# Moving two 256x256 products into a gather-paced pass, and loading constant rows inside other stages

## The chip, the cores and the metric

The kernel runs on one core of a Trainium2 chip. The metric is the device time of one execution in microseconds; the value given for a kernel is the median of several executions. The profile is one execution recorded by the hardware profiler. Engines: PE is TensorE (PEld its weight loads), DVE is VectorE, ACT is ScalarE, POOL is GpSimd, SP is SyncE; SPq, PEq and so on are their instruction queues.

## The reference

The program is four graph layers, each followed by a feed-forward layer, on 3125 nodes of 256 features and 50000 edges. Each part adds its result to x. The change is mostly in the third graph layer (`L2_gnn`). What it computes, as the kernel sees it:

```python
h = layernorm(x)
for step in range(3):
    h = channel_mix(h @ fc_w[step].T + fc_b[step], ch_w[step])   # 4 channels of 64
    h = relu(norm_in * segment_sum(edge_weight * (norm_out * h)[src], dst) + ch_b[step])
    x = x + h @ mlp_w[:, step * 256:(step + 1) * 256].T          # this step's share of the MLP
x = x + mlp_b
```

The MLP over the three concatenated results is computed as three products, one for each step, each added to the node features. All of it is in float32.

## The kernel before

The node features stay in SBUF as `C.X` (128 partitions, 25 tiles of nodes, 256 features). The program is a row of stages. Each is a `phase` with one block; within it the five engines run their own instruction streams and meet at semaphores. When a phase ends, its semaphores are cleared and all engines meet at a barrier (line 68), so no stage overlaps the next.

One step of the third graph layer runs these stages:

- `turn` loads the table of the last step's result (`conv`) or normalises `C.X`, transposes its 25 tiles on PE, and ACT copies them to `xT` in SBUF.
- `add_product` (line 2069; at steps 1 and 2, and once more behind the loop with a bias) multiplies `xT` by one 256x256 block of the MLP's weights. For each tile ACT copies its piece of `xT` to `x` (line 2105), PE runs two float32 matmuls (line 2096; the trace shows four records), and DVE adds the result to `C.X` (line 2119). SP loads the weights at the start (line 2083), and PE waits for them. At step 1 it multiplies the result of step 0, and so on.
- `channel_mix` (line 1995) runs the step's two small products on `xT` and writes the table `mixed`. DVE clears `mix` first (line 2057), then SP loads the weights (lines 2015 to 2019).
- `load_rows` (line 1459) is a stage that only loads: SP issues the DMAs of constant rows, broadcast to 128 partitions (line 1474), and waits until they have landed.
- `weight_rows` (line 580) is the weighted pass. The edges lie sorted, two slots a row, in 221 rows of 128 partitions. For each row POOL gathers two tiles of 128 source rows by indirect DMA (line 598) into a ring of 12 rows, ACT scales each by its edge weight (line 610) into 4 buffers, PE sums the two through matmuls with the identity (line 621) into 4 PSUM banks, DVE carries the running sum on (`state`, line 634) in 6 buffers, and SP stores each state (line 643).
- `join_runs` gathers the ends of the runs (line 1101), adds what crosses partitions, and scales, biases (line 1255) and stores the result.

`load_rows` is also called once in the first graph layer and once before the routing pass of the third feed-forward layer (each ahead of `project`, two rows), and once in the fourth graph layer ahead of `turn` and `project` (seven loads). `project` (line 1349) multiplies `xT` by one or more weights; SP loads these first (line 1381), and PE and DVE wait for all its loads (`loads`) before their first matmul and copy (lines 1421 and 1451).

## Time and profile before

| | us |
|---|---|
| median of 3 runs | 9969.61 (9965.11 to 9973.52) |
| the profiled execution | 9978.9 |
| its span | 9977.2 |

Busy share of the span: PE 57%, PEld 44%, DVE 53%, POOL 50%, ACT 31%. The mean granted TensorE clock is 0.72 of full speed. How to read the rows further below: a timeline gives start, duration, engine, line, operation, output and inputs, the number of instructions merged (x), and in brackets the engine's idle time before it with what ended it. Instructions of one kind that follow closely are merged to one line, whose duration spans them all. Starts are microseconds from the span's start.

### The profile page before, as it was taken

Reading aid. Unit: us, or ns where it says so; the run is one execution under the profiler, and the core shown is the slowest. Engines: PE = TensorE matmul, PEld = TensorE weight load, DVE = VectorE, ACT = ScalarE, POOL = GpSimd, SP = SyncE. Lnnn points to the kernel's source line nnn. Section 1 sums busy time; section 2 is a strip of 40 time slices with the busy share of each in tenths; the row PEclk is TensorE's granted clock in tenths of the full one; section 3 lists DMA queues with packets and bytes.
Section 4 is the critical chain, followed back from the end, with each engine's and each line's share of the span. In section 5 each row is a group of like instructions: output and inputs, shape, how many; then the busy total and the mean of one; then the engine's idle time right before and its main releaser. Section 6 shows DMA issues by size and latency. Waiting matters only on the chain. (4 is left out here: it accounts for less than half of the span.)

```text
span 9977.2 us, 106040 instructions
## 1 busy us (share of the span) xinstructions
PE 5730.5 (57%) x22765; PEld 4380.7 (44%) x22765; DVE 5329.3 (53%) x14872; ACT 3112.7 (31%) x9213; POOL 4957.9 (50%) x5076
## 2 busy tenths in 40 slices
PE   1333664835527776766763234786777755555496
PEld 1332443734417444434433223675666644333385
DVE  8664664558773112112126534457777766777432
ACT  1002881210003332332321036334666632333121
POOL 0775773157600774774773757204544534776201
PEclk9998776967758667667665555797878876555698
DMA  1322652545400553553551101005666643554254
GB/s 58 51 49 59 160 157 83 182 112 159 137 17 29 157 157 116 158 153 121 158 150 51 39 13 13 19 30 175 188 185 187 188 132 101 135 136 128 91 182 147
DMA packets 754698, 1138.38 MB, mean 114 GB/s; under 512 B 179239, under 2 KB 569051, under 8 KB 753851
## 3 DMA queue, kind: packets, MB, share of 16 engines
q0 software_dynamic: 245568, 612.79, 23.5%
q1 hardware_dynamic: 508666, 520.67, 16.3%
q8 instruction: 138, 2.26, 0.1%
q14 instruction: 326, 2.66, 0.1%
HBM read 798.04 MB, written 334.92 MB: 114 GB/s over the span
## 5 line engine op out<-in xcount | busy, mean ns | idle before, releaser
L598 POOL DMA_INDIRECT G<-l_mixed,src_main x1326 | 1255.9, 947 | 843.5 <-POOLq L68 440.3
L621 PE MATMUL psum<-weighed,ident 128*128 128x256 f32 x2652 | 1192.7, 597 | 513.8 <-ACT weighed L610 510.1
L716 PE MATMUL psum<-weighed,ident 128*128 128x260 f32 (+2 forms) x2380 | 850.8, 515 | 767.3 <-DVE state L781 340.8
L931 PE MATMUL psum_s<-weighed,ident 128*128 128x258 f32 (+1 forms) x2652 | 986.5, 527 | 440.4 <-ACT weighed L883 437.0
L621 PEld LDWEIGHTS psum<-weighed,ident 128*128 128x128 f32 x2652 | 680.1, 283 | 1024.8 <-ACT weighed L610 929.8
L716 PEld LDWEIGHTS psum<-weighed,ident 128*128 128x128 f32 x2380 | 605.9, 289 | 1011.9 <-issue 388.5
L634 DVE SCALAR_TENSOR_TENSOR state<-state,cont_main,psum 128x256 f32<-128x256 f32 x660 | 316.9, 480 | 1336.1 <-PE psum L621 1336.1
L848 POOL DMA_INDIRECT G<-l_left,src_main x884 | 855.0, 967 | 269.4 <-issue 269.4
L684 POOL DMA_INDIRECT G<-l_source,src_main x884 | 839.0, 949 | 281.3 <-issue 238.9
L931 PEld LDWEIGHTS psum_s<-weighed,ident 128*128 128x128 f32 x2652 | 657.5, 266 | 703.5 <-ACT weighed L883 596.7
L610 ACT ACTIVATE weighed<-G,weight_main 128x256 f32<-128x256 f32 x1326 | 600.9, 500 | 1103.7 <-DMA G<-l_mixed,src_main 1103.7
L844 POOL DMA_INDIRECT T<-l_right,tgt_main x442 | 434.2, 982 | 914.7 <-ACT weighed L883 457.2
L883 ACT ACTIVATE weighed<-G,weighed 128x128 f32<-128x128 f32 (+1 forms) x2210 | 736.0, 410 | 12.1
L705 ACT ACTIVATE weighed<-G,weighed 128x64 f32<-128x64 f32 (+1 forms) x2992 | 665.2, 312 | 10.2
L450 POOL DMA_INDIRECT records_main<-rec,place x392 | 401.6, 1024 | 373.6 <-DVE rec L423 251.1
L859 ACT ACTIVATE minus_t<-T 128x512 f32<-128x512 f32 (+1 forms) x442 | 218.3, 494 | 917.7 <-DMA G<-l_left,src_main 660.5
L1006 DVE SCALAR_TENSOR_TENSOR state<-state,fade,psum_s 128x129 f32<-128x129 f32 (+1 forms) x1100 | 353.5, 371 | 256.7 <-PE psum_s L931 200.8
L920 PE MATMUL psum_e<-row,turned 128*128 128x1 f32 x1768 | 283.6, 282 | 350.7 <-DVE bent L966 336.4
L1837 POOL DMA_INDIRECT got<-expert_y,place x100 | 94.8, 948 | 755.6 <-DMA expert_y<-yr 725.7
L920 PEld LDWEIGHTS psum_e<-row,turned 128*128 128x128 f32 x1768 | 286.4, 241 | 415.2 <-issue 390.5
L954 DVE TENSOR_TENSOR larger<-G,minus_t 128x1024 f32<-128x1024 f32 (+1 forms) x442 | 419.7, 950 | 59.6 <-ACT minus_t L859 36.9
L431 PE MATMUL psum<-offset_main,hot_t 128*128 x784 | 177.9, 389 | 360.0 <-DVE hot_t L402 360.0
(419 smaller groups left out, 11861.4 us busy)
## 6 DMA issues: line engine op xcount, KB each, us to landing
run<-state SPq DMA_DIRECT2D x663, 128.0 KB, 1.9
run<-state SPq DMA_DIRECT2D x442, 129.0 KB
w1s<-in_L_ffn_w SPq DMA_DIRECT2D x32, 1024.0 KB, 7.5
w2s<-in_L_ffn_w SPq DMA_DIRECT2D x32, 1024.0 KB, 5.9
run<-state SPq DMA_DIRECT2D x221, 132.0 KB, 1.8
run<-state SPq DMA_DIRECT2D x221, 130.0 KB, 2.7
run<-state SPq DMA_DIRECT2D x221, 128.5 KB
rows_i<-in_dst_rows SPq DMA_DIRECT2D x56, 448.0 KB, 5.0
```

Source lines behind the costliest of these rows:

```text
L598: pool.indirect_dma_start(out=G[:, r % RING, k, :], out_offset=None, in_=e.source, in_offset=bass.IndirectOffsetOnAxis(ap=g.src[:, r * K + ...
L610: last = act.activation(weighed[:, r % WR, k, :], G[:, r % RING, k, :], ACT.Copy, scale=g.weight[:, r, k:k + 1])
L621: last = pe.matmul(psum[:, r % WR, 0:F], C.ident[:], weighed[:, r % WR, k, :], start=(k == 0), stop=(k == K - 1))
L684: pool.indirect_dma_start(out=G[:, r % RING, k, :], out_offset=None, in_=e.source, in_offset=bass.IndirectOffsetOnAxis(ap=g.src[:, r * K + ...
L705: last = act.activation(weighed[:, r % WR, k, mine], G[:, r % RING, k, mine], ACT.Copy, scale=weighed[:, r % WR, k, F + h:F + h + 1])
L716: last = pe.matmul(psum[:, r % PB, 0:W], C.ident[:], weighed[:, r % WR, k, :], start=(k == 0), stop=(k == K - 1))
L844: pool.indirect_dma_start(out=T[:, r % RING, :], out_offset=None, in_=e.target, in_offset=bass.IndirectOffsetOnAxis(ap=g.tgt[:, r:r + 1], ...
L848: pool.indirect_dma_start(out=G[:, r % RING, k, :], out_offset=None, in_=e.source, in_offset=bass.IndirectOffsetOnAxis(ap=g.src[:, r * K + ...
L883: last = act.activation(weighed[:, r % WR, k, at:at + f], G[:, r % RING, k, at:at + f], ACT.Copy, scale=weighed[:, r % WR, k, at + f:at + ...
L920: last = pe.matmul(psum_e[:, at:at + 1], turned[:, r % 2, h, k, :], att_cols[:, HD + h:HD + h + 1], start=True, stop=True)
L931: last = pe.matmul(psum_s[:, r % 2, part, 0:w], C.ident[:], weighed[:, r % WR, k, part * w:(part + 1) * w], start=(k == 0), stop=(k == K - 1))
L954: v.tensor_tensor(larger[:, r % 2].rearrange("p k (h f) -> p k h f", h=H), G[:, r % RING].rearrange("p k (h g) -> p k h g", h=H)[:, :, :, ...
```

## The change

It has three parts. `weight_rows` takes an optional product: in the second and third step, PE multiplies one tile of `xT` by the MLP's block behind the matmuls of rows 20, 28, ... 212, DVE adds it to `C.X` behind the state of two rows later, and SP loads the weights at the start. `xT` feeds PE directly; there is no copy to `x`. Both `add_product` stages inside the loop are gone; the one behind it stays. `weight_rows` also takes loads, and the bias row of each step is loaded by it; its SP waits for that at its end. And `project` takes `also`, loads that it issues behind its weights and counts in what PE and DVE wait for; the other three `load_rows` stages are replaced by it. `load_rows` is removed.

```diff
--- before.py
+++ after.py
@@ -577,7 +577,7 @@
         return wide(ap, 2, each) if self.inner == "h" else wide(ap, 3, each)
 
 
-def weight_rows(nc, C, e, run_rows, last_state):
+def weight_rows(nc, C, e, run_rows, last_state, loads, product):
 
     g, F, K, R = e.graph, e.feats, SLOTS, e.graph.R
     RING, WR, SR = 12, 4, 6
@@ -588,6 +588,16 @@
         psum = ph.ps("psum", [P, WR, 512])
         gathered, stored = ph.sem_ring("gathered", RING), ph.sem_ring("stored", SR)
         weighed_made, summed, state_made = ph.sem("weighed_made"), ph.sem("summed"), ph.sem("state_made")
+        rows_loaded = ph.sem("rows_loaded")
+        if product is not None:
+            xT, weight = product
+            w = ph.sb("w", [P, DC, D])
+            psum_w = ph.ps("psum_w", [P, 2, 512])
+            w_loaded, multiplied, added = ph.sem("w_loaded"), ph.sem("multiplied"), ph.sem("added")
+
+        def tile_at(r):
+            return (r - 20) // 8 if product is not None and r >= 20 and (r - 20) % 8 == 0 and (r - 20) // 8 < NT else None
+
         with nc.Block() as block:
             @block.gpsimd
             def _(pool):
@@ -621,6 +631,15 @@
                         last = pe.matmul(psum[:, r % WR, 0:F], C.ident[:], weighed[:, r % WR, k, :],
                                          start=(k == 0), stop=(k == K - 1))
                     last.then_inc(summed, 1)
+                    t = tile_at(r)
+                    if t is not None:
+                        pe.wait_ge(w_loaded, 16)
+                        if t >= 2:
+                            pe.wait_ge(added, t - 1)
+                        for k in range(DC):
+                            last = pe.matmul(psum_w[:, t % 2, 0:D], xT[:, k, t * P:(t + 1) * P], w[:, k, :],
+                                             start=(k == 0), stop=(k == DC - 1))
+                        last.then_inc(multiplied, 1)
 
             @block.vector
             def _(v):
@@ -633,16 +652,25 @@
                     else:
                         v.scalar_tensor_tensor(state[:, r % SR, :], state[:, (r - 1) % SR, :], g.cont[:, r:r + 1],
                                                psum[:, r % WR, 0:F], ALU.mult, ALU.add).then_inc(state_made, 1)
+                    t = tile_at(r - 2)
+                    if t is not None:
+                        v.wait_ge(multiplied, t + 1)
+                        v.tensor_tensor(C.X[:, t, :], C.X[:, t, :], psum_w[:, t % 2, 0:D], ALU.add).then_inc(added, 1)
                     v.drain()
                 v.tensor_copy(last_state[:], state[:, (R - 1) % SR, :])
 
             @block.sync
             def _(sp):
+                if product is not None:
+                    sp.dma_start(w[:], weight.rearrange("(k p) c -> p k c", p=P)).then_inc(w_loaded, 16)
+                for to, of in loads:
+                    sp.dma_start(to, of).then_inc(rows_loaded, 16)
                 for r in range(R):
                     sp.wait_ge(state_made, r + 1)
                     sp.dma_start(run_rows[:, r, :], state[:, r % SR, :]).then_inc(stored[r % SR], 16)
                 for s in range(SR):
                     sp.wait_ge(stored[s], 16 * ((R - s + SR - 1) // SR))
+                sp.wait_ge(rows_loaded, 16 * len(loads))
 
 
 def sum_rows(nc, C, e, run_rows, last_state, top):
@@ -1035,7 +1063,7 @@
                     sp.wait_ge(stored[s], 16 * NP_ * ((R - s + SR - 1) // SR))
 
 
-def edge_pass(nc, C, e, finish, att=None):
+def edge_pass(nc, C, e, finish, att=None, loads=(), product=None):
 
     g, F, H = e.graph, e.feats, e.heads
     R = g.R
@@ -1052,7 +1080,7 @@
         last_state = keep("last_state", [P, W])
         top = keep("top", [P, R + 1, H])
         if e.score == "weight":
-            weight_rows(nc, C, e, run_rows[0], last_state)
+            weight_rows(nc, C, e, run_rows[0], last_state, loads, product)
         elif e.score == "sum":
             sum_rows(nc, C, e, run_rows[0], last_state, top)
         else:
@@ -1346,7 +1374,7 @@
                         last.then_inc(taken, 1)
 
 
-def project(nc, C, xT, jobs, cols, K=D, extra=0, at_ends=None, heads=None):
+def project(nc, C, xT, jobs, cols, K=D, extra=0, at_ends=None, heads=None, also=()):
 
 
     KB, J = K // P, len(jobs)
@@ -1366,7 +1394,7 @@
             graph, ends_table, ends_at, ends_n = at_ends
             zeros = ph.sb("zeros", [P, graph.R * ends_n])
             zero_made, zero_sent, ends_sent = ph.sem("zero_made"), ph.sem("zero_sent"), ph.sem("ends_sent")
-        loads = sum(16 * (1 + (job[1] is not None)) for job in jobs)
+        loads = sum(16 * (1 + (job[1] is not None)) for job in jobs) + 16 * len(also)
 
         def spot(i, j):
             return slice((j % 2) * GRP, (j % 2 + 1) * GRP) if J > 1 else bass.ds(i * GRP, GRP)
@@ -1381,6 +1409,8 @@
                     sp.dma_start(w[:, j], weight.rearrange("(k p) c -> p k c", p=P)).then_inc(loaded, 16)
                     if bias is not None:
                         sp.dma_start(b[:, j], bias.broadcast_to([P, cols])).then_inc(loaded, 16)
+                for to, of in also:
+                    sp.dma_start(to, of).then_inc(loaded, 16)
                 if at_ends is not None:
                     sp.wait_ge(zero_made, 1)
                     sp.dma_start(ends_table.rearrange("(p r) h -> p (r h)", p=P), zeros[:]).then_inc(zero_sent, 16)
@@ -1454,25 +1484,6 @@
                             post(v, rows[:, spot(i, j), :], scratch)
                             v.drain()
                         v.sem_inc(ready, 1)
-
-
-def load_rows(nc, pairs, scales=()):
-
-    with phase(nc) as ph:
-        loaded = ph.sem("loaded")
-        with nc.Block() as block:
-            @block.vector
-            def _(v):
-                if scales:
-                    v.wait_ge(loaded, 16 * len(pairs))
-                for row, factor in scales:
-                    v.tensor_scalar(row, row, factor, None, ALU.mult)
-
-            @block.sync
-            def _(sp):
-                for to, of in pairs:
-                    sp.dma_start(to, of).then_inc(loaded, 16)
-                sp.wait_ge(loaded, 16 * len(pairs))
 
 
 def pick_top(v, scratch, score, chosen, E, K):
@@ -2285,7 +2296,7 @@
         source, target = dram("l0_source", (NP, D + 4)), dram("l0_target", (NP, 4))
         ends = dram("l0_target_ends", (P * main.R, 4))
         with turned() as xT, rows((P, 2, D)) as (att,):
-            load_rows(nc, [(att[:, k, :], a["L0_gnn_att"][k:k + 1, :].broadcast_to([P, D])) for k in range(2)])
+            att_rows = [(att[:, k, :], a["L0_gnn_att"][k:k + 1, :].broadcast_to([P, D])) for k in range(2)]
 
             def scores(v, r, scratch):
                 for k in range(2):
@@ -2296,7 +2307,7 @@
                     v.drain()
 
             project(nc, C, xT, [(a["L0_gnn_W"], None, scores, [(source, 0, D + 4), (target, D + 4, 4)])], D, extra=8,
-                    at_ends=(main, ends, D + 4, 4))
+                    at_ends=(main, ends, D + 4, 4), also=att_rows)
         edge_pass(nc, C, Pass(main, source, target, D, D + 4, 4, 0.01, "sum", "f", main.is_edge, dead=-1000.0,
                               target_ends=ends),
                   ToNodes(C))
@@ -2335,15 +2346,13 @@
 
         mixed, conv = dram("l2_mixed", (NP, D)), dram("l2_conv", (NP, D))
         for step in range(3):
-            with (turned() if step == 0 else turned(table=conv, norm=False)) as xT:
-                if step:
-                    add_product(nc, C, xT, a["L2_gnn_mlp_w"][(step - 1) * D:step * D, :])
+            with (turned() if step == 0 else turned(table=conv, norm=False)) as xT, rows((P, D)) as (bias,):
                 channel_mix(nc, C, xT, a["L2_gnn_fc_w"][step], a["L2_gnn_fc_b"][:, step * DC:(step + 1) * DC],
                             a["L2_gnn_ch_w"][step], main.norm_out, mixed)
-            with rows((P, D)) as (bias,):
-                load_rows(nc, [(bias[:], a["L2_gnn_ch_b"][step:step + 1, :].broadcast_to([P, D]))])
                 edge_pass(nc, C, Pass(main, mixed, None, D, D, 1, None, "weight", "f", None),
-                          ToTable(conv, D, bias=bias, scale=main.norm_in))
+                          ToTable(conv, D, bias=bias, scale=main.norm_in),
+                          loads=[(bias[:], a["L2_gnn_ch_b"][step:step + 1, :].broadcast_to([P, D]))],
+                          product=(xT, a["L2_gnn_mlp_w"][(step - 1) * D:step * D, :]) if step else None)
         with turned(table=conv, norm=False) as xT:
             add_product(nc, C, xT, a["L2_gnn_mlp_w"][2 * D:3 * D, :], bias=a["L2_gnn_mlp_b"])
         if layers == 5:
@@ -2358,7 +2367,7 @@
             ends = dram("l2_target_ends", (P * route.R, 4))
             with split_features() as parts:
                 with turned(parts=parts) as xT, rows((P, 2, 16)) as (att,):
-                    load_rows(nc, [(att[:, k, :], a["L2_ffn_att"][k:k + 1, :].broadcast_to([P, 16])) for k in range(2)])
+                    att_rows = [(att[:, k, :], a["L2_ffn_att"][k:k + 1, :].broadcast_to([P, 16])) for k in range(2)]
 
                     def scores(v, r, scratch):
                         for k in range(2):
@@ -2369,7 +2378,7 @@
                             v.drain()
 
                     project(nc, C, xT, [(a["L2_ffn_W_gat"], None, scores, [(source, 0, 20), (target, 20, 4)])], 16, extra=8,
-                            at_ends=(route, ends, 20, 4))
+                            at_ends=(route, ends, 20, 4), also=att_rows)
                 edge_pass(nc, C, Pass(route, source, target, 16, 20, 4, 0.2, "sum", "f", route.is_any,
                                        target_ends=ends),
                           ToTable(agg, 16, raw=True))
@@ -2401,15 +2410,15 @@
             return scores
 
         with rows((P, 2 * D), (P, D), (P, 2 * D), (P, D), (P, 2 * DC)) as (att1, att2, bias1, bias2, cols1):
-            load_rows(nc, [(att1[:, k * D:(k + 1) * D], a["L3_gnn_a1"][k:k + 1].broadcast_to([P, D])) for k in range(2)]
+            att_rows = ([(att1[:, k * D:(k + 1) * D], a["L3_gnn_a1"][k:k + 1].broadcast_to([P, D])) for k in range(2)]
                       + [(bias1[:, k * D:(k + 1) * D], a["L3_gnn_b1"][k:k + 1].broadcast_to([P, D])) for k in range(2)]
                       + [(att2[:], a["L3_gnn_a2"].broadcast_to([P, D])), (bias2[:], a["L3_gnn_b2"].broadcast_to([P, D])),
-                         (cols1[:], a["L3_gnn_a1_cols"])])
+                            (cols1[:], a["L3_gnn_a1_cols"])])
             with turned() as xT:
                 project(nc, C, xT, [(a[f"L3_gnn_{name}"][:, k * D:(k + 1) * D], None,
                                      linear_part(att1[:, k * D:(k + 1) * D], 2, slope if side == 0 else 1.0),
                                      [(pairs[side][:, k * (D + 2):(k + 1) * (D + 2)], 0, D + 2)])
-                                    for side, name in enumerate(("W1l", "W1r")) for k in range(2)], D, extra=2, heads=2)
+                                    for side, name in enumerate(("W1l", "W1r")) for k in range(2)], D, extra=2, heads=2, also=att_rows)
             both = Pass(main, pairs[0], pairs[1], 2 * D, 2 * D + 4, 4, slope, "att", "b", main.is_any)
             both.parts = [Pass(main, None, None, D, D + 2, 2, slope, "att", "b", main.is_any) for k in range(2)]
             edge_pass(nc, C, both, [ToTable(hidden[:, k * D:(k + 1) * D], D, bias=bias1[:, k * D:(k + 1) * D])
```

## Rows read from the trace of the kernel before

**Rows 1.** The page: the span, the engines' busy times, and the weighted pass's gather.

```profile
span 9977.2 us, 106040 instructions
PE 5730.5 (57%) x22765; PEld 4380.7 (44%) x22765; DVE 5329.3 (53%) x14872; ACT 3112.7 (31%) x9213; POOL 4957.9 (50%) x5076
...
L598 POOL DMA_INDIRECT G<-l_mixed,src_main x1326 | 1255.9, 947 | 843.5 <-POOLq L68 440.3
```

**Rows 2.** The timeline inside the first weighted pass.

```profile
3232.71 0.95 POOL L598 DMA_INDIRECT G<-l_mixed,src_main  x1 [0.30 <-issue]
3232.91 1.36 PEld L621 LDWEIGHTS psum<-weighed,ident 128*128 128x128 f32 x4 [1.18 <-ACT weighed L610]
3232.91 2.08 PE L621 MATMUL psum<-weighed,ident 128*128 128x256 f32 x4 [0.46 <-ACT weighed L610]
...
3237.70 1.13 PE L621 MATMUL psum<-weighed,ident 128*128 128x256 f32 x4 [0.60 <-ACT weighed L610]
```

**Rows 3.** Second pass: us; busy (count) of PE, PEld, DVE, ACT, POOL; clock; DMA; GB/s.

```profile
3924.00:4479.00 555.00, 394.05 (x877) 224.13 (x878) 105.10 (x219) 199.40 (x440) 418.65 (x442) 0.64 0.53 156
```

**Rows 4.** The timeline of add_product in the second step, and channel_mix's first instruction.

```profile
3844.43 0.37 SPq L2083 DMA_DIRECT2D w<-in_L_gnn_mlp_w  x1
...
3847.74 23.51 PE L2096 MATMUL psum<-w,x 128*128 128x256 f32 x100 [5.18 <-DMA w<-in_L_gnn_mlp_w]
...
3872.75 0.27 DVE L2057 MEMSET mix<- 128x256 f32 x1 [0.83 <-PEq L68]
```

**Rows 5.** The timeline: channel_mix's start, load_rows and the pass's start; second step's load_rows.

```profile
3165.11 0.27 DVE L2057 MEMSET mix<- 128x256 f32 x1 [3.22 <-PEq L68]
...
3213.24 0.36 SPq L1474 DMA_DIRECT2D row<-in_L_gnn_ch_b  x1
3217.65 0.98 POOL L598 DMA_INDIRECT G<-l_mixed,src_main  x1 [225.39 <-POOLq L68]
...
3920.34 0.36 SPq L1474 DMA_DIRECT2D row<-in_L_gnn_ch_b  x1
```

**Rows 6.** The timeline in join_runs: DVE beside POOL's gathers.

```profile
3788.39 1.49 DVE L1195 TENSOR_TENSOR got<-got,banks 128x1280 f32<-128x1280 f32 x1 [5.26 <-DMA got<-run,end_row_main]
3789.27 0.95 POOL L1101 DMA_INDIRECT got<-run,end_row_main  x1 [0.30 <-issue]
3789.98 1.49 DVE L1252 TENSOR_TENSOR got<-got,norm_in_main 128x1280 f32<-128x1280 f32 x1
...
3790.52 1.77 POOL L1101 DMA_INDIRECT got<-run,end_row_main  x1 [0.30 <-issue]
```

**Rows 7.** Line 68, SP's release behind the first step's load_rows: ns, start.

```profile
L68 SPq EVENT_SEMAPHORE  x1: 17/17/17, 3216.9 to 3216.9; - x1
```

**Rows 8.** The timeline at the other load_rows stages and behind them.

```profile
862.85 0.82 SPq L1474 DMA_DIRECT2D row<-in_L_gnn_att  x2
867.01 0.38 SPq L1381 DMA_DIRECT2D w<-in_L_gnn_W  x1
...
870.24 11.09 PE L1421 MATMUL psum<-w,x 128*128 128x256 f32 x40 [9.22 <-DMA w<-in_L_gnn_W]
...
5818.70 0.81 SPq L1474 DMA_DIRECT2D row<-in_L_ffn_att  x2
5823.25 0.38 SPq L1381 DMA_DIRECT2D w<-in_L_ffn_W_gat  x1
...
5825.55 10.82 PE L1421 MATMUL psum<-w,x 128*128 128x16 f32 x50 [16.66 <-ACT x L1430]
...
6646.66 0.83 SPq L1474 DMA_DIRECT2D row<-in_L_gnn_a  x2
...
6653.34 1.75 DVE L1297 BATCH_NORM_STATS2 stats<-node_features 128x6 f32 x5 [7.85 <-PEq L68]
...
6682.37 0.97 SPq L1381 DMA_DIRECT2D w<-in_L_gnn_W1r  x2
...
6687.65 10.54 PE L1421 MATMUL psum<-w,x 128*128 128x256 f32 x40 [8.07 <-DMA w<-in_L_gnn_W1r]
```

## The prediction

> **What bounds the kernel now.** I read the page first: one core, a span of 9977.2 us, and no engine busy for more than 57% of it [rows 1]. No single engine sets the end. The program is a row of stages, each closed by a barrier of all engines, so what an edit is worth is read between two barriers. The costliest group is the gather of the weighted pass, 1326 indirect DMAs of 947 ns on POOL, that is 442 in each of three passes [rows 1]. The timeline inside one pass [rows 2] shows what sets its pace: a gather takes 0.95 us and its issue 0.30, so one begins every 1.25 us, and two make a row, so a row takes 2.50 us. In the same row PE has one group of four matmul records: 2.08 us long in some rows, 1.13 us in others [rows 2]. The two lengths are its two clocks, 1.2 and 2.4 GHz; over a whole pass the granted clock is 0.64 [rows 3], so both occur, and the worst case is 2.08 of 2.50. ACT and DVE have 199 and 105 us of work in 555, POOL 419 and the issue gaps between [rows 3]. So in the weighted pass POOL is the bound, and PE has 0.42 us free per row at its slow clock and 1.37 at its fast one.
>
> The third graph layer's add_product is the opposite: a stage of its own in which PE works 23.5 us in 100 records and POOL and the queues stand idle [rows 4]. Everything from barrier to barrier there is on the path. The same is true of load_rows: a DMA issue, a landing, a barrier, and every engine waiting [rows 5].
>
> **Part 1: two add_product stages go.** In the second step the old stage issues its weight load at 3844.43, directly behind a barrier, and the next stage's memset runs at 3872.75 [rows 4]. Without the stage that memset would run at about 3844.55, since it starts some 0.1 us behind the barrier. That is 28.2 us. The third step has the same stage with the same counts; two stages give 56.4 us. ACT's copies into x go with it and are not moved: the new code feeds xT to PE as it lies.
>
> channel_mix now follows turn directly, with PE having done less just before. The first step of before is exactly that order. From its memset to the next stage's first issue it took 3213.24 - 3165.11 = 48.13 us, where the second step, behind add_product, took 3920.34 - 3872.75 = 47.59 [rows 4, 5]. I charge the difference, 0.5 us, twice: minus 1.0.
>
> **Part 2: the product inside the weighted pass.** Per tile it adds four matmul records of the old shapes (stationary 128x128, moving 128x256, f32), as many as a row has, so 1.13 to 2.08 us of PE; 25 tiles in each of two passes, in every eighth row from row 20 on. At the slow clock eight rows and one product need 9 x 2.08 = 18.7 us of PE in 8 x 2.50 = 20.0 us of POOL. PE falls behind by at most 2.08 - 0.42 = 1.7 us and catches up 0.42 per row, in four rows. POOL may run 11 rows ahead of ACT before it waits. ACT waits for PE's sum of three rows before, 7.5 us back, of which its own work and PE's take 3.0: 4.5 us of slack against 1.7. So neither waits. The last product is in row 212 of 0 to 220, and eight more rows give back 3.4 us against 2.08, so the pass ends on time. Price 0; bounds from minus 1 us a pass (PE at its fast clock at the end: 1.13 in place of 2.08) to plus 1.7 a pass if the lateness is not made up.
>
> DVE gets one add per tile. Its nearest kin is the state update, 105.1 us in 219, or 0.48 each [rows 3]; with both, DVE has under 1 us in a row of 2.50. It waits for multiplied two rows after the product was issued; PE finishes the product before that row's own sum, for which DVE waits anyway, so the wait is met on arrival. Behind it on DVE stand the later state updates, and behind those SP's stores, which have six buffers. Price 0.
>
> The open question is whether that add can hold POOL. The trace has both kinds of neighbour in the stage after the pass [rows 6]. A gather from 3789.27 ran beside a DVE TENSOR_TENSOR that takes one input from PSUM and took its usual 0.95 us. A gather from 3790.52 ran beside a TENSOR_TENSOR with both inputs in SBUF and took 1.77. The new add reads PSUM, so I take 0, nearest to the first row. The other end is 0.82 us each, 50 x 0.82 = 41 us. The Trainium skill (SBUF — State Buffer, section "Who interferes with whom") says that a DVE instruction with two SBUF inputs contends with a GpSimd instruction that reads SBUF, and that one with at most one SBUF input outside the two-port modes does not. By that rule the add is free; the two gathers agree with it. Had both inputs come from SBUF, the rule would put up to 41 us against this change.
>
> SP gets a weight load and a bias load ahead of its stores. SP is idle then: its first store waits for the first state, some 7 us in. The loads may push back the first gather's landing by a microsecond or so, and ACT and PE have room to catch up. Price 0, at most 1 us a pass.
>
> **Part 3: six load_rows stages go.** In the three steps the row's issue is at 3213.24 and the first gather of the pass at 3217.65, 4.41 us later [rows 5]. POOL begins 0.75 us after the barrier at 3216.9 [rows 7], and this start remains, so 3.7 us go. Three alike give 11.0 us. In the first layer 862.85 to 867.01 is 4.2 us, before the routing pass 5818.70 to 5823.25 is 4.5, and in the fourth layer 6646.66 to 6653.34 less a start of 0.3 is 6.4 [rows 8]. Together 15.1 us.
>
> What comes back: these three put their rows behind project's weights, and PE waits for all loads. In the first layer the weight's issue ends at 867.39 and PE starts at 870.24, 2.85 later. Two more issues of 0.41 make that 0.8 us later. Before the routing pass PE waits for ACT and starts at 5825.55; now it waits for 5823.63 + 0.82 + 2.85 = 5827.3, so 1.7 later. In the fourth layer PE starts 4.3 us after the last of four weight issues; seven more issues, at the 0.83 a pair of [rows 8] and with the little gaps between, take some 3.2 us, so 3.2 later. Bounds for this last: 1.7 (the rows land 2.85 after their issue, not 4.3) and 5 (six rows of 131 KB queued behind the weights, 0.79 MB at the 156 GB/s of the pass [rows 3]). Sum 5.7 us, between 4 and 7.5. The rows are used only after a matmul and its copy, so nothing else waits.
>
> **Sum.** 56.4 - 1.0 + 0 + 11.0 + 15.1 - 5.7 = 75.8 us off the span, 9977.2 to 9901.4. The profiled execution took 9978.9 us with what lies around its span, 9.3 above the median of the runs shown, 9969.61, and those spread over 8 us. The saving carries over to the median: 9893.8.
>
> **Rivals.** (a) The add holds POOL after all, up to 41 us: 9935. For it: the 1.77 us gather. Against it: the PSUM row. 5%. (b) PE becomes the bound of the two passes. The place is the eight rows with a product at the slow clock, nine groups in 20.0 us; the point from which it decides is 20.0 / 9 = 2.22 us a group, and the whole gain is gone at (20.0 + 76 / 50) / 9 = 2.39. What could bring it there: each group has four weight loads of 0.34 us (1.36 in sum), which today lie beside the matmuls [rows 2]. If a change of operands between row and product left half of them uncovered, a group would take 2.08 + 0.68 = 2.76, nine of them 24.8, 4.8 over, and 50 x 4.8 is 240 us: 10134. Against it: add_product changes its operands in every tile too and did 100 such records in 23.5 us, 0.94 a tile [rows 4]. 2% for slower than before. Another 3% for a part of it, all loads uncovered in the product alone: 8 x 2.08 + 2.08 + 1.36 = 20.1, 0.1 over, 4 us in sum: 9898. (c) The moved product does not fall in the free time but delays the end of each pass, and the row loads cost their upper bounds: 76 less 3.4, 2 and 1.8, so 9901. 15%; it lies in the range. (d) The stages' removal saves less because the barrier's cost moves, not goes: something else would be late next, such as a transfer that the stage had covered. No row names one: behind the barriers the next engine started within 0.8 us [rows 5, 7]. If half of the six load_rows' net 20 us stayed: 9904. 5%. My forecast: 70%.
>
> **How the numbers follow.** The range starts from the forecast. Down: 2 if PE ends both passes at its fast clock, 1 if channel_mix loses nothing, 1.7 if the rows land early, and 8 for the spread of the runs: 9881. Up: the 7.2 us of (c), 8 for the spread, and a quarter of (a), 10 us: 9919. So 9880 to 9920; it takes in (d) and the small loss of (b), and leaves out (a) at its full price and (b) as a loss, 7 in 100, and what no row showed. What can be told from no change is about 0.2%, 20 us: the forecast is at 76. Faster by more than that 0.96, within it 0.02, slower 0.02.
>
> **What would show each step.** The add_product group shrinks from 300 matmul records to the 100 of the one that stays, with a bias; the memset of channel_mix some 28 us earlier against the turn before it. The pass: gathers still 1.25 us apart, 553 us from first to last, and PE's idle time per pass down by 25 to 50 us; granted clock in it perhaps above 0.64. Beside each new add a gather of 0.95; if it is above 1.1, (a) holds. If POOL waits for ACT in the pass, (b) holds. At project in the fourth layer PE's first matmul should come some 7.5 us after the last weight issue. The forecast is wrong if the row period of the pass moves by even 0.1 us: that alone is 442 x 0.1 = 44 us.

## The result and the profile after

The changed kernel takes 9888.82 us (9885.94 to 9892.41, six runs) against 9970.53 for the kernel before on the same chip (9965.11 to 9973.52, six runs): a ratio of 0.9917, with a 95% interval of 0.9906 to 0.9927. In us that is 81.7 off, between 73 and 94. The forecast was 9893.8 in a range of 9880 to 9920, with 75.8 us off.

The page of the kernel after, the rows that answer to [rows 1], with PE's group of the weighted pass:

```profile
span 9885.3 us, 105318 instructions
PE 5660.1 (57%) x22765; PEld 4364.2 (44%) x22765; DVE 5330.2 (54%) x14872; ACT 3094.3 (31%) x9163; POOL 4958.1 (50%) x5076
...
L608 POOL DMA_INDIRECT G<-l_mixed,src_main x1326 | 1255.9, 947 | 776.1 <-POOLq L68 373.0 <-issue 297.4 <-ACT weighed L620 105.7
L631 PE MATMUL psum<-weighed,ident 128*128 128x256 f32 x2652 | 1113.3, 563 | 525.2 <-ACT weighed L620 521.2
```

The gathers are what they were: 1326 of 947 ns. Their idle time behind barriers fell from 440.3 us [rows 1] to 373.0, by 67.3: two stages of 28.2 and three of 3.7. ACT has 50 instructions fewer, add_product's copies. PE has as many matmuls as before and yet 70 us less busy time (5730.5 before [rows 1]).

The timeline of after around the stages that went, in step 2 and the end of step 3's turnaround:

```profile
3761.55 0.29 DVE L660 COPY last_state<-state 128x256 f32<-128x256 f32 x1
...
3829.34 0.27 DVE L2068 MEMSET mix<- 128x256 f32 x1 [19.71 <-PEq L68]
...
3876.60 0.38 SPq L665 DMA_DIRECT2D w<-in_L_gnn_mlp_w  x1
3877.03 0.46 SPq L667 DMA_DIRECT2D row<-in_L_gnn_ch_b  x1
3877.27 0.94 POOL L608 DMA_INDIRECT G<-l_mixed,src_main  x1 [75.27 <-POOLq L68]
...
4435.79 0.29 DVE L660 COPY last_state<-state 128x256 f32<-128x256 f32 x1
```

The row of before that stands for the first of these, the end of its first pass:

```profile
3776.74 0.29 DVE L637 COPY last_state<-state 128x256 f32<-128x256 f32 x1 [0.44 <-issue]
```

From the pass's last copy to channel_mix's memset before took 3872.75 - 3776.74 = 96.01 us [rows 4], after 3829.34 - 3761.55 = 67.79: 28.22 less. The first gather now comes 0.67 us behind SP's first issue of the stage (the weights', 3876.60), where it came 4.41 us behind the row's [rows 5].

The windows of the three weighted passes of after (us; busy time and count of PE, PEld, DVE, ACT, POOL; granted clock; DMA share; GB/s). The first has no product, the others have 25 each. They answer to [rows 3]:

```profile
3203.90:3757.00 553.10, 399.34 (x876) 227.16 (x876) 104.67 (x218) 199.01 (x440) 418.63 (x442) 0.63 0.53 157
3876.00:4429.00 553.00, 376.56 (x975) 234.06 (x976) 112.94 (x243) 198.50 (x438) 417.65 (x441) 0.73 0.54 157
4554.00:5107.00 553.00, 381.62 (x979) 237.22 (x980) 113.44 (x244) 199.42 (x440) 417.26 (x441) 0.73 0.53 157
```

A product pass has 100 more matmuls than the pass without, and PE is busy 18 to 23 us less in the same 553 us. From the first to the last gather start the second pass takes 552.1 us before and after alike (the rows stand in experiment 4). The clock of those passes is 0.73 where it was 0.64 [rows 3] and where the first pass still has 0.63.

The timeline of after at one product, in the second pass:

```profile
3932.60 2.07 PE L631 MATMUL psum<-weighed,ident 128*128 128x256 f32 x4 [0.74 <-ACT weighed L620]
...
3934.47 1.91 PE L640 MATMUL psum_w<-w,xT 128*128 128x256 f32 x4
...
3936.18 2.25 PE L631 MATMUL psum<-weighed,ident 128*128 128x256 f32 x8
...
3938.60 0.95 POOL L608 DMA_INDIRECT G<-l_mixed,src_main  x1 [0.30 <-issue]
...
3938.86 0.41 DVE L658 TENSOR_TENSOR node_features<-node_features,psum_w 128x256 f32<-128x256 f32 x1
...
3939.80 1.13 PE L631 MATMUL psum<-weighed,ident 128*128 128x256 f32 x4 [1.36 <-ACT weighed L620]
```

PE is at its slow clock up to the product and falls one row behind. The next line holds the groups of two rows, eight matmuls in 2.25 us: that is the fast clock. A row later PE waits for ACT again. The gather beside the new add takes 0.95 us.

The three projects of after, timeline, with SP's issue and PE's start; they answer to [rows 8]:

```profile
859.40 0.94 SPq L1413 DMA_DIRECT2D row<-in_L_gnn_att  x2
863.97 2.47 PE L1451 MATMUL psum<-w,x 128*128 128x256 f32 x5 [6.85 <-DMA row<-in_L_gnn_att]
...
5728.15 6.82 DVE L1347 TENSOR_TENSOR x_low<-xT,x_high 128x6400 fp32r<-128x6400 f32 x1 [6.27 <-ACT xT L1372]
5740.45 4.84 PE L1451 MATMUL psum<-w,x 128*128 128x16 f32 x22 [14.55 <-DMA row<-in_L_ffn_att]
...
6562.26 1.73 DVE L1325 BATCH_NORM_STATS2 stats<-node_features 128x6 f32 x5 [1.42 <-PEq L68]
6590.71 0.97 SPq L1409 DMA_DIRECT2D w<-in_L_gnn_W1r  x2
6594.61 0.43 SPq L1413 DMA_DIRECT2D row<-in_L_gnn_a_cols  x1
6598.81 1.62 PE L1451 MATMUL psum<-w,x 128*128 128x256 f32 x3 [10.35 <-DMA row<-in_L_gnn_a_cols]
```

In all three PE now waits for a row that it does not use. Before the routing pass the wait had been for ACT [rows 8].

### The profile page after: what moved, and what is told of

Same layout as the page of the kernel before. It is cut to its first block and busy times, and to the rows that moved or that the text cites. A ratio compares the mean times of both kernels' runs of the same rounds, so it can differ in the third digit from the quotient of the medians.

```text
span 9885.3 us, 105318 instructions
## 1 busy us (share of the span) xinstructions
PE 5660.1 (57%) x22765; PEld 4364.2 (44%) x22765; DVE 5330.2 (54%) x14872; ACT 3094.3 (31%) x9163; POOL 4958.1 (50%) x5076
## 5 line engine op out<-in xcount | busy, mean ns | idle before, releaser
L608 POOL DMA_INDIRECT G<-l_mixed,src_main x1326 | 1255.9, 947 | 776.1 <-POOLq L68 373.0
L631 PE MATMUL psum<-weighed,ident 128*128 128x256 f32 x2652 | 1113.3, 563 | 525.2 <-ACT weighed L620 521.2
L631 PEld LDWEIGHTS psum<-weighed,ident 128*128 128x128 f32 x2652 | 651.0, 270 | 976.3 <-ACT weighed L620 886.7
L744 PEld LDWEIGHTS psum<-weighed,ident 128*128 128x128 f32 x2380 | 604.6, 289 | 1013.3 <-issue 391.8
```

The costliest lines, as they stand in the source:

```text
L608: pool.indirect_dma_start(out=G[:, r % RING, k, :], out_offset=None, in_=e.source, in_offset=bass.IndirectOffsetOnAxis(ap=g.src[:, r * K + ...
L631: last = pe.matmul(psum[:, r % WR, 0:F], C.ident[:], weighed[:, r % WR, k, :], start=(k == 0), stop=(k == K - 1))
L744: last = pe.matmul(psum[:, r % PB, 0:W], C.ident[:], weighed[:, r % WR, k, :], start=(k == 0), stop=(k == K - 1))
```

## Experiments

The theory: the time went with the barriers and landings of the eight stages that were removed, and the moved work costs nothing because the gathers set the pace of the pass. Rivals: the product is nearly at a bound of PE; DVE's new instruction holds POOL; part of the gain is something else. Experiments 1 to 4 ran on one chip beside a kernel before at 9986.75 us (9978.18 to 9993.99), 5 to 8 on another beside 9970.02 (9964.98 to 9973.76), the last two beside 9979.28. They are compared by ratio or within their group.

**1. The product alone.** The rows keep their stages.

```diff
-            att_rows = [(att[:, k, :], a["L0_gnn_att"][k:k + 1, :].broadcast_to([P, D])) for k in range(2)]
+            load_rows(nc, [(att[:, k, :], a["L0_gnn_att"][k:k + 1, :].broadcast_to([P, D])) for k in range(2)])
...
+                load_rows(nc, [(bias[:], a["L2_gnn_ch_b"][step:step + 1, :].broadcast_to([P, D]))])
...
-                          loads=[(bias[:], a["L2_gnn_ch_b"][step:step + 1, :].broadcast_to([P, D]))],
```

> The product moves into the weighted pass, all six load_rows stages stay. Theory: POOL's gathers pace the pass and the product is free, so two stages of 28.2 us go and channel_mix changes by under 1: 57 us less than before, 9914 us by the medians of 9970.5 before. Rival, barriers: if the gain of the whole change came partly from something the two parts do together, this run and the next do not add up to 82 us. Rival, PE bound: under 40 us gained, first to last gather of the second pass over 553 us.

Measured: 9919.73 us (9912.63 to 9929.99), ratio 0.9937 (0.9923 to 0.9951), 67 us off by the medians, 49 to 77 by the interval. The 55.4 of the prediction's part 1 lie in it. From the first to the last gather start the second pass takes 552.1 us (3893.9 to 4446.0), not over 553 as the rival of a PE bound would have it.

**2. The loads alone.** add_product stays in all steps.

```diff
+                if step:
+                    add_product(nc, C, xT, a["L2_gnn_mlp_w"][(step - 1) * D:step * D, :])
...
-                          product=(xT, a["L2_gnn_mlp_w"][(step - 1) * D:step * D, :]) if step else None)
+                          )
```

> The six load_rows stages go, both add_product stages stay in their place. Theory: 3 x 3.7 us at the weighted passes, and by the traces 3.0, 1.4 to 2.1 and 3.6 net at the three project stages, 19 to 20 us in all: 9951 us. If the loads cost their upper bound at project it is 17 us; if the gain of 82 us that was measured holds more than the 76 us forecast because of the loads, it is 25 us here and 57 in the run above.

Measured: 9958.87 us (9956.38 to 9967.13), ratio 0.9973 (0.9962 to 0.9983): 28 us off by the medians, 17 to 38 by the interval. The prediction's 11.0 + 15.1 - 5.7 = 20.4 lie in it, and so do the 25 us that the expectation gives for a larger gain by the loads; the runs do not tell the two apart. The two parts add up: 0.0063 + 0.0027 = 0.0090, where both together gave 0.0083. So neither needs the other, and some seven tenths of the gain are the product's.

**3. Every product computed four times.** The same sum is started anew four times in its bank; the last stands.

```diff
-                        for k in range(DC):
+                        for k in range(4 * DC):
...
-                                             start=(k == 0), stop=(k == DC - 1))
+                                             start=(k % DC == 0), stop=(k % DC == DC - 1))
```

> The changed kernel with each product computed four times in a row into the same PSUM (the result is the same): eight rows then hold 12 groups of four matmul records. Rival, PE bound at a clock that stays as it was: 12 x 2.08 = 25.0 us in place of 20.0, 50 times 5.0, so 250 us more than the changed kernel, 10138 us, and POOL waits for ACT. Theory: more work on PE in this pass comes with a higher granted clock (0.64 in the passes before, 0.73 with the product), at 2.4 GHz 12 groups need 13.6 us, so POOL stays the bound: 9889 us within 10, granted clock in the second pass 0.8 or more.

Measured: 9896.99 us (9891.83 to 9904.18), ratio 0.991 (0.9895 to 0.9925), beside 0.9917 for the change itself. Eight rows now have twelve groups in place of nine, and no cost can be told: at the slow clock twelve groups would need 12 x 2.08 = 25.0 us of PE in the 20.0 us of eight rows, 5.0 more than there are. The clock rose to 0.78 (rows at experiment 4), a little short of the 0.8 expected.

**4. A product in every row.** From row 21 on each row without a product computes one into a bank that nobody reads: two groups in each row in place of nine in eight.

```diff
-            psum_w = ph.ps("psum_w", [P, 2, 512])
+            psum_w = ph.ps("psum_w", [P, 3, 512])
...
+                    elif product is not None and r > 20:
+                        for k in range(DC):
+                            pe.matmul(psum_w[:, 2, 0:D], xT[:, k, 0:P], w[:, k, :], start=(k == 0), stop=(k == DC - 1))
```

> The changed kernel with one more product of the same size behind every row from 21 on that has none; its result goes to a PSUM bank that nothing reads. Eight rows hold 16 groups. Rival, PE bound at the slow clock: 33.3 us in place of 20.0, 50 times 13.3, 665 us more, 10554 us. Theory: the clock rises to 2.4 GHz with steady work, 16 groups take 8 x 1.13 + 8 x 0.94 = 16.6 us, POOL stays the bound: 9889 us within 10, granted clock in the second pass over 0.9. In between, if the clock stays mixed: 0 to 665 us, and the clock of the pass tells.

Measured: 9894.14 us (9887.67 to 9897.30), ratio 0.9906 (0.989 to 0.9921). No cost can be told. The windows of the second pass, 3885 to 4425 us, of after, experiment 3 and experiment 4, in this order (columns as above):

```profile
3885.00:4425.00 540.00, 372.13 (x964) 231.37 (x964) 111.55 (x240) 195.31 (x432) 408.66 (x432) 0.74 0.54 157
```
```profile
3885.00:4425.00 540.00, 405.70 (x1258) 280.54 (x1259) 110.27 (x238) 194.92 (x430) 408.37 (x433) 0.78 0.53 157
```
```profile
3885.00:4425.00 540.00, 423.57 (x1644) 301.38 (x1644) 111.48 (x240) 194.88 (x430) 408.48 (x431) 0.97 0.56 157
```

Experiment 4 has 70% more matmuls than after and 14% more busy time, since the granted clock rose from 0.74 to 0.97. POOL moves the same 157 GB/s. The gathers of the second pass (ns shortest/median/longest, first and last start), of before, after, experiment 3 and experiment 4:

```profile
L598 POOL DMA_INDIRECT G<-l_mixed,src_main x442: 944/946/957, 3924.8 to 4476.9; - x148
```
```profile
L608 POOL DMA_INDIRECT G<-l_mixed,src_main x442: 944/946/958, 3877.3 to 4429.3; - x148
```
```profile
L608 POOL DMA_INDIRECT G<-l_mixed,src_main x442: 944/946/957, 3882.8 to 4434.9; - x148
```
```profile
L608 POOL DMA_INDIRECT G<-l_mixed,src_main x442: 947/949/958, 3879.0 to 4432.3; - x148
```

From first to last they take 552.1, 552.0, 552.1 and 553.3 us. The 553.3 are no price of the products: the first pass of experiment 4, which has none, takes 553.3 too, with the same median of 949 ns.

At the slow clock two groups of 2.08 us would have needed 4.16 us of a 2.50 us row; at the fast one they need 2.26, and that is the clock they got. The rival of a PE bound is refuted far beyond the load of the change.

**5. The kernel after again,** as the reference of this group.

> The changed kernel again, as the reference of the runs beside it. By its first measurement 0.9917 of before (0.9906 to 0.9927). The two parts alone, on another chip, gave 0.9937 and 0.9973, whose gains add up to 0.0090; if this ratio comes out between 0.990 and 0.992 the two parts add up and nothing is left to explain.

Measured: 9887.34 us (9884.14 to 9890.47), ratio 0.9917 (0.9904 to 0.9931): the first result again, on another chip.

**6. One more DVE add in each row of the product passes, both inputs in SBUF.** It writes a tile that nobody reads; 442 adds in all, of the new add's size.

```diff
+            junk = ph.sb("junk", [P, D])
...
+                    if product is not None:
+                        v.tensor_tensor(junk[:], C.X[:, 0, :], C.X[:, 1, :], ALU.add)
```

> The changed kernel with one more DVE add in every row of the two passes with a product, 128x256 f32, both inputs in SBUF, into a scratch tile that nothing reads. Theory: such an add holds POOL's gather, as the 1.77 us gather in join_runs showed, by up to its own 0.42 us. If it holds one gather in every row for all its length it costs 442 x 0.42 = 186 us, if it meets a gather half of the time 90 us; the longest gathers should exceed 1.2 us. Rival: the gather reads SBUF only for a short moment of its 0.95 us, then under 20 us.

**7. The same add with one input in PSUM.**

```diff
-                        v.tensor_tensor(junk[:], C.X[:, 0, :], C.X[:, 1, :], ALU.add)
+                        v.tensor_tensor(junk[:], C.X[:, 0, :], psum[:, r % WR, 0:F], ALU.add)
```

> The same extra add in every row, but one of its inputs is the row's sum in PSUM. Theory: it does not touch POOL: gathers stay at 0.95 us, DVE has 0.48 + 0.42 of 2.50 us, the time is that of the changed kernel within 8 us (the end of each pass comes 0.5 us later). Rival (a) of the prediction, a DVE add holds POOL whatever its inputs: as the run with two SBUF inputs, 90 us or more.

Measured: 9921.95 us (9913.23 to 9926.11) with two SBUF inputs, ratio 0.995 (0.9935 to 0.9965), and 9899.17 (9889.12 to 9900.95) with one in PSUM, 0.9927 (0.9912 to 0.9942). The gathers of the second pass (ns shortest/median/longest, first and last start), of the repeated kernel after, of experiment 6 and of experiment 7:

```profile
L608 POOL DMA_INDIRECT G<-l_mixed,src_main x442: 944/946/955, 3877.2 to 4429.2; - x148
```
```profile
L609 POOL DMA_INDIRECT G<-l_mixed,src_main x442: 946/949/1199, 3882.7 to 4446.5; - x148
```
```profile
L609 POOL DMA_INDIRECT G<-l_mixed,src_main x442: 946/949/958, 3880.0 to 4433.2; - x148
```

First to last start: 552.0, 563.8 and 553.2 us. Reading two SBUF tiles stretches single gathers to 1199 ns. The measure for the pass is the first pass of experiment 6 itself, which has no such add: 553.3 us, its gathers at a median of 949 ns like those of experiment 7. Against it the second pass is 10.5 us longer, and the third, 565.7 us (4569.3 to 5135.0), 12.4. Together 22.9 us for 442 adds, 0.052 each, and the medians of experiments 6 and 7 are 22.8 apart. The expectation had 90 us or more, or under 20 if the gather can be held only for a short moment: the second is much nearer, and the rows below show why. With a PSUM input no gather of the second pass is longer than 958 ns. Experiment 7 is 12 us above after all the same, but its second pass, 553.2 us, is as long as its first, which has no such add, and where the 12 us lie was not followed to the end; its lowest run (9889.12) lies among those of after.

The timeline of experiment 6 shows when an add holds a gather:

```profile
3996.06 0.42 DVE L652 TENSOR_TENSOR junk<-node_features 128x256 f32<-128x256 f32 x1 [0.89 <-PE psum L632]
3996.36 0.95 POOL L609 DMA_INDIRECT G<-l_mixed,src_main  x1 [0.31 <-issue]
...
3997.61 0.95 POOL L609 DMA_INDIRECT G<-l_mixed,src_main  x1 [0.30 <-ACT weighed L621]
3997.77 0.43 DVE L652 TENSOR_TENSOR junk<-node_features 128x256 f32<-128x256 f32 x1 [0.89 <-PE psum L632]
...
3998.77 0.42 DVE L652 TENSOR_TENSOR junk<-node_features 128x256 f32<-128x256 f32 x1 [0.19 <-PE psum L632]
3998.87 1.15 POOL L609 DMA_INDIRECT G<-l_mixed,src_main  x1 [0.30 <-issue]
```

The third gather starts while an add has 0.32 us to go (3999.19 - 3998.87) and is 0.20 us longer. The second has started 0.16 us before its add and is not touched. The first starts when the add has 0.12 left, and is not touched either. In join_runs the add had 3791.47 - 3790.52 = 0.95 left and the gather was 0.82 longer [rows 6]. In these two held gathers the price is what was left of the add, less 0.12 or 0.13.

The whole trace of experiment 6 says the same. Of the 884 gathers in its two product passes, 154 started with 0.14 to 0.38 us of such an add to go; each was longer by that rest less 0.12 to 0.13, 23.3 us in all, which is the lengthening of the passes. Another 15 started within 0.05 us of an add's start and were not held; there the add took 0.46 to 0.50 us in place of 0.43. In experiment 7, 199 gathers started with more than 0.14 us of its add to go, and none of them took over 0.96.

**8. add_product of the last step inside its turn, and project's wait split.** A version that takes what was left: the third product runs tile by tile behind the transposes of its turn, and PE in project waits for weights alone, DVE for the rows.

```diff
-        loads = sum(16 * (1 + (job[1] is not None)) for job in jobs) + 16 * len(also)
+        loads = sum(16 * (1 + (job[1] is not None)) for job in jobs)
+        rows_in = ph.sem("rows_in")
...
-                    sp.dma_start(to, of).then_inc(loaded, 16)
+                    sp.dma_start(to, of).then_inc(rows_in, 16)
...
+                if also:
+                    v.wait_ge(rows_in, 16 * len(also))
...
+                def multiply(t):
...
+                    pe.wait_ge(taken, t + 1)
...
+                        last = pe.matmul(psum_w[:, t % 3, 0:D], xT[:, k, t * P:(t + 1) * P], w[:, k, :],
+                                         start=(k == 0), stop=(k == DC - 1))
```

> Meant to beat the changed kernel: the add_product that is left is computed inside the turn ahead of it (product of a tile three tiles behind its transpose, bias added by DVE meanwhile), and PE at project waits for the weights alone, only DVE for the constant rows. PE needs 25 x (0.24 + 0.94) = 29.5 us behind the first load's landing where the two stages took about 41 in all: 7 to 12 us less. The split wait starts PE up to 0.6, 1.9 and 2.8 us earlier at the three places, but DVE's first copy needs the rows too: 2 to 5 us. Together 9 to 17 us below the changed kernel, 0.1 to 0.17%. Rival: PE at the slow clock in turn, 25 x (0.5 + 2.0) = 62 us: 20 us slower.

Measured: 9877.21 us (9874.83 to 9882.85), ratio 0.9907 (0.9892 to 0.9922). The runs (four) lie wholly below those of after on this chip (five), and the medians are 10.1 us apart; the intervals of the two ratios overlap. The timeline of experiment 8, from the third pass's last copy through the fused product to the next stage's memset:

```profile
5113.56 0.29 DVE L660 COPY last_state<-state 128x256 f32<-128x256 f32 x1
...
5173.07 1.97 PE L1389 MATMUL psum<-ident,rows 128*128 128x128 f32 x8 [18.38 <-SPq L1322]
5174.83 1.92 PE L1377 MATMUL psum_w<-w,xT 128*128 128x256 f32 x4
...
5204.61 1.08 DVE L217 MEMSET blank<- 128x1224 int32 x1 [1.12 <-PEq L68]
```

And the same two ends in the repeated kernel after:

```profile
5109.88 0.29 DVE L660 COPY last_state<-state 128x256 f32<-128x256 f32 x1
...
5207.18 1.08 DVE L217 MEMSET blank<- 128x1224 int32 x1 [1.03 <-PEq L68]
```

5204.61 - 5113.56 = 91.05 against 97.30: 6.2 us less, where 7 to 12 were expected. It is less than the 28.2 of a whole stage, because the 25 tiles in turn now carry product and add too; from 5178.59 on they come 1.08 us apart, a product's four matmuls in 1.03 us and two transposes. The trace of experiment 9 gives the split wait 7 us, where 2 to 5 were expected here. So the 10.1 us lie in the 9 to 17 of the expectation with one part below its range and the other above, which is in part luck. This is the best version that was run.

**9. The split wait alone** (the first three pieces of the diff of experiment 8).

> The changed kernel with PE at project waiting for the weights alone and DVE for weights and constant rows. By the changed kernel's trace PE starts 0.7, 2 and 2.8 us later at the three places than it did with the rows loaded ahead; this takes that back on PE. Theory: DVE's first copy still waits for the rows, so 1 to 3 us in all, below what the medians can tell. Rival: all of it comes back, 5 us.

Measured: 9893.35 us (9887.69 to 9895.14), ratio 0.9913 (0.9897 to 0.993). Runs cannot tell it from after. PE's start in the fourth layer's project can; the timeline of experiment 9:

```profile
6596.24 6.96 PE L1452 MATMUL psum<-w,x 128*128 128x256 f32 x23 [7.78 <-DMA w<-in_L_gnn_W1r]
```

PE waits for the weight again, 7.78 us where after waits 10.35. From the first weight issue to the edge pass's first gather into G it took 129.5 us, as before, against 132.2 in after; before the routing pass 47.2, as before, against 49.7; and in the first layer 66.2, as before, against 67.9. So all that the loads cost at these places, 2.7, 2.5 and 1.8 us, was PE's wait. The theory of the expectation, that DVE's wait for the rows keeps most of it, was wrong; its rival, that all comes back, is what the trace shows. It is 7.0 us in sum, which the medians are too coarse to show.

**10. A second profile of the kernel before,** to see what scatter there is between two profiles of one kernel.

> The kernel before once more, for a second profile. Between the first two profiles the edited stages account for 76 of 92 us of span; 3.3 us of the rest lie ahead of the first edit and 3.8 between the first and the second. If this is scatter from execution to execution, this profile puts the end of the first sort and the start of the third graph layer nearer to the changed kernel's than to the first profile's, by 3 us or more; if it is an effect of the change, they stand where the first profile has them.

Measured: a span of 9980.1 us, 2.9 above the first. The last matmul of the sort ahead of the first layer started at 761.2 us against 758.1; in after and its repetition it started at 754.7 and 754.6. So it moved by 3.1 us between two profiles of one kernel, and away from after: neither of the two outcomes that the expectation names.

## Why the prediction was right, point by point

The sum of the stages touched, read in the two profiles of before and after as the prediction read them:

| step of the prediction | forecast | measured, us off |
|---|---|---|
| two add_product stages | 28.2 + 28.2 | 28.2 + 28.1 |
| channel_mix behind turn | -0.5 -0.5 | +0.3 -0.6 |
| three load_rows in the steps | 3 x 3.7 | 3.7 + 3.8 + 3.7 |
| the passes themselves | 0 | 1.5 (no product) + 0.1 + 0.1 |
| first layer's rows and project | 4.2 - 0.8 = 3.4 | 2.4 |
| routing's rows and project | 4.5 - 1.7 = 2.8 | 2.1 |
| fourth layer's rows and project | 6.4 - 3.2 = 3.2 | 6.4 - 2.8 = 3.6 |
| sum | 75.8 | 77.0 |

The last three come from pairs of rows. First layer: from the last group of transposes' copies to PE's start, 870.24 - 860.62 = 9.62 before, 863.97 - 856.72 = 7.25 after. Routing: from DVE's `x_low` to PE's start, 5825.55 - 5811.13 = 14.42 before, 5740.45 - 5728.15 = 12.30 after. Fourth layer: 7.85 us of wait ahead of BATCH_NORM_STATS2 [rows 8] became 1.42, and PE starts 6598.81 - (6594.61 + 0.43) = 3.8 us behind the last row issue, 7.1 behind the last weight issue where it was 4.3; the prediction said 7.5.

- **add_product: right to 0.1 us.** Here the stage was worth its length from barrier to barrier.
- **channel_mix: the term was mis-sized.** It was put at 1.0 back from one pair of steps; measured it came to 0.3 back over the two, and the sign differed between them. The forecast took a difference of half a us between two steps of one profile for an effect of the order of stages; no run shows such an effect.
- **The product in the pass, price 0: right,** with the mechanism of the prediction (PE one row behind, then even again) in the rows. One reading was off and harmless: ACT waits for PE's sum of four rows before (`r - WR + 1` of `summed`, WR = 4), 10.0 us back and not 7.5, so its slack is 7.0 us and not 4.5. The clock in it was not costed and made the margin larger than forecast, next.
- **PE's idle time: wrong.** It was to fall by 25 to 50 us a pass. It rose: 555.00 - 394.05 = 161.0 before [rows 3], 553.00 - 376.56 = 176.4 after. The prediction had "granted clock perhaps above 0.64" but priced the added matmuls at the clock of before. No time hung on it, since PE was not the bound. The group of the moved product's matmuls in after, and of the one add_product that stays (ns shortest/median/longest, first and last start):

```profile
L640 PE MATMUL psum_w<-w,xT x200: 378/381/635, 3934.5 to 5089.7; 128*128 128x256 f32 x100
```
```profile
L2107 PE MATMUL psum<-w,x x100: 378/380/764, 5182.4 to 5205.6; 128*128 128x256 f32 x100
```

  The records went from 300 of add_product to 100, and 200 in the passes, as named. The moved ones have a median of 381 ns, like those of a stage in which PE works without a pause: most of them ran at the fast clock.
- **DVE's add, price 0 against 41 us: right.** After has 0.95 us beside it, and of experiment 7's 199 gathers that started with such an add running none took over 0.96. The rule cited from the Trainium skill (SBUF — State Buffer, section "Who interferes with whom") held in both directions: experiments 6 and 7 differ only in where one input lies, and only the one with two SBUF inputs stretched gathers. The rival's size was wrong, though: by experiment 6 an add with two SBUF inputs costs 0.052 us on average, so 50 of them 2.6 us and not 41. The 0.82 of [rows 6] is what an add of 1.49 us costs when a gather happens to start with most of it to go. The new add is 0.41 long, and in after a gather started while it ran in only 4 of 50 cases. The expectation for experiment 6 had the same flaw and was too high by two times or more.
- **The rows of the steps: right.** Their cover is the pass's first 7 us, as said.
- **The rows in project: right in sum, each within 1 us.** What was late next was as named: PE's wait for rows it does not need. Two issues took 0.94 in place of 0.82, and PE started 3.6 and 3.4 us after the last of them in place of 2.85, so the first layer and routing gave less than forecast, and the fourth layer gave 0.4 more. Experiment 9 shows what came back as 1.8, 2.5 and 2.7 us, 7.0 in sum, where the forecast had 0.8, 1.7 and 3.2, 5.7 in sum within 4 to 7.5.

The whole is 81.7 by medians, and the touched stages give 77.0; the difference of 4.7 is less than the interval of the medians, 73 to 94. The two spans differ by more, 9977.2 - 9885.3 = 91.9. Of the 14.9 that the touched stages do not give, part is chance in which runs were profiled: that of before (9978.9 with what lies around its span) was 8.4 above its median, that of after (9887.0) 1.8 below. Part sits in stages in which no line changed, such as 3.3 us ahead of the first edit (850.48 against 847.17 for the first layer's reciprocal). It is the same in both profiles of after (847.14 in the second), but the two of before differ by 3.1 us there (853.60 in experiment 10), and experiment 9, a variant of after, has 852.63. So these profiles do not tell whether the change, the build or the single execution moves it, and the cause stays open; every forecast of this kernel carries a few us of it.

## What to carry to other kernels

Where a kernel is a row of stages with barriers, price each stage from barrier to barrier, and look for a neighbour whose bound is another engine: small PE work put beside gathers cost nothing here that could be told, at four times its size and with a product in every row too. When loads are moved to join others, give them a semaphore of their own; sharing one made PE wait for rows that only DVE uses, 1.8 to 2.7 us at a place. Do not price added work on TensorE from the slow clock alone: read which clock the stretch was granted, and expect it to change with the load.

## What the runs showed of the hardware

- **More PE work, a higher clock, less busy time.** In the weighted pass the granted clock was 0.64 with one group of four matmuls a row, 0.73 with a product in every eighth row, 0.78 with four times that product there, and 0.97 with a product in every row; PE's busy time in 540 us was 372 us with 964 matmuls and 424 with 1644. The levels are the two clocks of 1.2 and 2.4 GHz in changing shares. What the chip looks at to grant them these runs do not show.
- **A DVE add with two SBUF inputs holds a gather only if it runs as the gather starts,** and then for its own rest less 0.12 to 0.13 us: 154 gathers of experiment 6, by 0.02 to 0.25 us each. An add that started 0.16 us into a gather did nothing. On average that was 0.052 us an add. With one input in PSUM (experiment 7) none of 199 such gathers took over 0.96 us.
- **The same code takes a few us more or less from profile to profile.** The gathers of the weighted passes had a median of 949 ns in experiments 2, 4, 6 and 7 and of 946 in the other eight profiles, with no line of the gather changed; over 1326 of them that is 4 us. Each kernel that was profiled twice had 946 both times. What decides it stays open.
